# A decoder layer: rotary query products ahead of the scores, weight loads in parts, key rows spread by DMA, and the last tile's softmax in two halves

### What is the reference?

```python
q_c, kv_c = q @ W_dq, kv @ W_kvc                   # q: normalised x, kv: ctx_2048
q_nope = (q_c @ W_uq).reshape(b, lq, H, HD)         # H = 16, HD = 128
q_rope = _rope((q_c @ W_qr).reshape(b, lq, H, R), lq)   # R = 64
k_nope, v = (kv_c @ W_uk).reshape(b, lk, H, HD), (kv_c @ W_uv).reshape(b, lk, H, HD)
k_rope = _rope(kv_c @ W_kr, lk)
scores = (einsum(q_nope, k_nope) + einsum(q_rope, k_rope)) * scale
scores = where((k_ids <= seg_id) & (k_ids >= seg_id - 8), scores, NEG)
out = einsum(softmax(scores), v).reshape(b, lq, H * HD) @ W_o

x = x + self_attention(layernorm(x), weight_qkv, weight_out)      # causal, 16 heads of 16
x = x + cross_attention(layernorm(x), ctx_2048, itok)             # the lines above
x = x + ternary_ffn(layernorm(x), weight, bias)                   # quantised rows, ternary weights
```

### What was edited?

- On TensorE both groups of rotary query products stand ahead of the scores of tile i.
- The cross weights, the context and `w_o` (in four parts) are loaded over steps 1 to 14 of stage A, and tile 0 of x in two halves by two queues.
- The key rows `kvn` are turned by 4 transposes per group in place of 32 matmuls of 64x64; ScalarE copies each half, and a DMA writes it into the other half of the partitions.
- GpSimd rotates key groups 2 and 3; VectorE keeps groups 0 and 1.
- Steps 15 to 17 of stage B have an order of their own (`step_end`): tile 15's mask, maximum, subtraction, exponential, sums and normalisation run in two halves of the heads, half 0 on GpSimd and half 1 on VectorE; the last result is added on VectorE.

```diff
-def softmax_on_vector(i):
-
-
-    return i == NT - 1
+def last(t):
+
+    return t == NT - 1
+
+
+def masks_of(t):
+
+    return NT + 1 if t >= NT - 1 else t + 1
...
+        def heads_in(tile, p, width, half):
+
+            heads = half_heads(half)
+            return tile[:, p, heads.start * width:heads.stop * width].rearrange("p (h k) -> p h k", k=width)
+
+        def half_heads(half):
+            return slice(0, H) if half is None else slice(HP * half, HP * half + HP)
+
+        def submax(eng, t, p, width, maxed, exped, done, half=None):
...
+            eng.dma_start(xall[rows[0], 0, :], x_cols[0][0:NPT // 2]).then_inc(x_first, 16)
...
-            def load_cross_weights():
-                eng.dma_start(cos_t[:, :], cos_c).then_inc(in_cross_w, 16)
...
-                for dst, src in ((wuq_t[:, :, :], w_uq_t), (wuk_t, w_uk_t), (wuv_t, w_uv_t), (wo, w_o)):
-                    eng.dma_start(dst, src).then_inc(in_cross_w, 16)
...
+            def load_weights(i):
+
+                if i == 1:
+                    eng.dma_start(cos_t[:, :], cos_c).then_inc(in_cross_w, 16)
+                    eng.dma_start(sin_t[:, :], sin_c).then_inc(in_cross_w, 16)
+                    eng.dma_start(sin_q[:, :], sin_q_c).then_inc(in_cross_w, 16)
+                if i == 2:
+                    for s in range(2):
+                        eng.dma_start(wq_rope[:, :, R * s:R * (s + 1)], w_qr_pairs[s]).then_inc(in_cross_w, 16)
+                if i == 3:
+                    eng.dma_start(wk[:, :, 0:KVC], w_kvc.rearrange("(k p) c -> p k c", p=P)).then_inc(in_cross_w, 16)
+                    eng.dma_start(wdq[:, :, :], w_dq.rearrange("(k p) c -> p k c", p=P)).then_inc(in_cross_w, 16)
+                    eng.dma_start(wkvc_t[:, :], w_kvc_t).then_inc(in_cross_w, 16)
+                    eng.dma_start(wkr[:, :], w_kr).then_inc(in_cross_w, 16)
+                if i == 4:
+                    eng.dma_start(wuq_t[:, :, :], w_uq_t).then_inc(in_cross_w, 16)
+                if i == 5:
+                    eng.dma_start(wuk_t, w_uk_t).then_inc(in_cross_w, 16)
+                if i == 6:
+                    eng.dma_start(wuv_t, w_uv_t).then_inc(in_cross_w, 16)
+                if 7 <= i < 7 + NG:
+                    load_ctx(i - 7)
+                if 11 <= i < 15:
+                    eng.dma_start(wo_parts[:, i - 11, :, :], wo_heads[i - 11]).then_inc(in_wo, 16)
...
+            def spread_rows(g):
+                eng.wait_ge(kvn_out, g + 1)
+                t = slice(GT * g, GT * (g + 1))
+                for b in range(BPT):
+                    eng.dma_start(kvn[rows[1 - b], t, b, :], kvn[rows[b], t, b, :]).then_inc(kvn_spread[g], 16)
+
             def step_a(i, p):
                 if live(i + 3) and i >= 0:
                     load_x(i + 3, 1 - p)
-                if i == 1:
-                    load_cross_weights()
-                if 4 <= i < 4 + NG:
-                    load_ctx(i - 4)
+                load_weights(i)
...
                 if i == -1:
+                    spread_rows(0)
                     spread_keys(1)
-                if i in (0, 1):
-                    spread_keys(i + 2)
+                if i == 0:
+                    spread_rows(1)
+                    spread_keys(2)
+                    spread_rows(2)
+                    spread_rows(3)
...
+            def rope_keys(g):
+
+                done = 3 * (g - 2)
+                eng.wait_ge(k_out, g + 1)
+                own, other = kall[KVC:, 0, GT * g:GT * (g + 1), :], k_sw[KVC:, g % 2, :, :]
+                for part, table in ((own, cos_t), (other, sin_t)):
+                    rot = part.rearrange("p t (b k) -> p (t b) k", b=BPT)
+                    need(eng, k_pool, done)
+                    eng.tensor_tensor(rot, rot, table[KVC:, None, :].to_broadcast([R, GT * BPT, N]), ALU.mult).then_inc(k_pool, 1)
+                    done += 1
+                eng.wait_ge(k_pool, done)
+                eng.tensor_tensor(own, own, other, ALU.add).then_inc(k_pool, 1)
+                eng.wait_ge(k_pool, done + 1)
+                eng.sem_inc(k_rot, 1)
+
             def step_b(i, p):
                 if i == -2:
                     inverse_root(0, p, b_mean, mv, ve, b_var, rstd, b_rstd)
                 if live(i - 2):
                     inverse_root(i - 2, p, c_mean, mv3, ve3, c_var, rstd3, c_rstd)
+                    if last(i):
+                        submax(eng, i, p, N, b_max, b_exp, b_diff, 0)
                     inverse_rms(i - 2, p)
+                    if last(i):
+                        normalise(eng, i, p, N, b_rec, b_pt_ps, 2, b_norm, 0)
                     biased(i - 2, p)
-                if live(i - 3):
+                if live(i - 3) and not last(i - 3):
                     add_feed_forward(i - 3, 1 - p)
-                if live(i) and not softmax_on_vector(i):
+                if live(i) and not last(i):
                     submax(eng, i, p, N, b_max, b_exp, b_diff)
...
+                if i == -1:
+
+                    eng.wait_ge(b_rstd, 3)
+                    eng.wait_ge(k_rot, 2)
+                    rope_keys(2)
+                    rope_keys(3)
+                if live(i) and not last(i):
                     normalise(eng, i, p, N, b_rec, b_pt_ps, 2, b_norm)
...
-            eng.dma_start(xall[:, 0, :], x_cols[0]).then_inc(x_in[0], 16)
+            eng.dma_start(xall[rows[1], 0, :], x_cols[0][NPT // 2:NPT]).then_inc(x_first, 16)
...
             def key_rows_out(g):
                 eng.wait_ge(kvn_ps, g + 1)
-                eng.activation(kvn[:, GT * g:GT * (g + 1), :, :], group_kvnp, ACT.Copy).then_inc(kvn_out, 1)
+
+                for b in range(BPT):
+                    final = eng.activation(kvn[rows[b], GT * g:GT * (g + 1), b, :], group_kvnp[rows[b], g % 2, :, :], ACT.Copy)
+                final.then_inc(kvn_out, 1)
...
+            def contexts_of(t, p, half):
+
+                eng.wait_ge(b_c_ps, t + 1 + half)
+                need(eng, b_y_ps, t - 1)
+                for odd in range(2):
+                    src = bank[odd][:, 0:2 * P] if half else quad[:, 2 + odd, 0:2 * P]
+                    final = eng.activation(ctxo[:, p, 4 * half:4 * half + 4, :].rearrange("p (h odd) t -> p odd h t", odd=2)[:, odd, :, :],
+                                          src.rearrange("p (h t) -> p h t", h=2), ACT.Copy)
+                final.then_inc(b_c, 1)
...
+            def step_end(i, p):
+
+                if last(i):
+                    p_t(i - 1, 1 - p, 0)
+                    p_t(i - 1, 1 - p, 1)
+                    exps(i, p, N, CROSS_SCALE, b_diff, b_norm, b_exp, 0)
+                    squares(i - 2, p)
+                    contexts(i - 1, 1 - p)
+                    exps(i, p, N, CROSS_SCALE, end_diff, b_norm, b_exp, 1)
+                    scaled(i - 2, p)
+                    x_q_t(i - 2, p)
...
-                    for b in range(BPT):
-                        for a in range(2):
-                            last = eng.matmul(group_kvnp[rows[a], j, b, :], kall[rows[0], 0, GT * g + j, N * b:N * b + N],
-                                              ident[rows[0], 0:KVC], start=True, stop=True)
-                last.then_inc(kvn_ps, 1)
+                    final = eng.transpose(group_kvnp[:, g % 2, j, :], kall[rows[0], 0, GT * g + j, :], ident[rows[0], 0:KVC])
+                final.then_inc(kvn_ps, 1)
...
             def weigh_b(t, p):
                 if t % GT == 0:
-                    eng.wait_ge(kvn_out, t // GT + 1)
+                    eng.wait_ge(kvn_spread[t // GT], 32)
                 eng.wait_ge(b_pt, 2 * t + 2)
 
-                eng.wait_ge(b_masked, upto(t + 2))
+                eng.wait_ge(b_masked, masks_of(t + 1))
...
+            def weigh_half(t, p, half):
+
+                eng.wait_ge(b_pt, 2 * t + 1 + half)
+                if half == 0:
+                    eng.wait_ge(b_masked, masks_of(t))
+                pv = pt[:, p, 512 * half:512 * half + 512].rearrange("p (h odd q) -> p h odd q", odd=2, q=P)
+                for b in range(BPT):
+                    for odd in range(2):
+                        dst = bank[odd][:, 0:2 * P] if half else quad[:, 2 + odd, 0:2 * P]
+                        for s in range(2):
+                            final = eng.matmul(dst[rows[s ^ odd], :].rearrange("p (h b q) -> p h b q", h=2, b=BPT)[:, :, b, :],
+                                              kvn[rows[s], t, b, :], pv[rows[s], :, odd, N * b:N * b + N], start=True, stop=True)
+                final.then_inc(b_c_ps, 1)
...
                 if heads_of[0] == 0:
                     eng.wait_ge(b_c, t + 1)
 
                     eng.wait_ge(b_qc, upto(t + 4))
+                    need(eng, c_x2, t)
+                elif last(t):
+                    eng.wait_ge(b_c, t + 2)
...
+            def step_end(i, p):
+
+                if last(i):
+                    scores_b(i, p)
+                    turn_p(i - 1, 1 - p, 0)
+                    turn_p(i - 1, 1 - p, 1)
+                    weigh_b(i - 1, 1 - p)
```

(100 more changed lines are left out.)

159 lines of the change are left out of this document (92 added, 67 removed).

### What did one profiled run look like?

One profiled execution on the slowest core, in us unless ns is written; L12 is line 12 of the kernel. 1 busy time (PEld: TensorE's weight loads), 2 busy tenths in 40 slices (PEclk: granted clock), 3 DMA queues, 4 the chain that ended last, 5 costly groups with the idle time before them and its releaser, 6 DMA issues. The chain is left out here.

```text
span 376.1 us, 14440 instructions
## 1 busy us (share of the span) xinstructions
PE 329.7 (88%) x6076; PEld 277.9 (74%) x6076; DVE 285.5 (76%) x585; ACT 160.8 (43%) x351; POOL 163.8 (44%) x214
## 2 busy tenths in 40 slices
PE   6949799998999999699999999999999999996661
PEld 5838677786877478688888897888889788875440
DVE  1557968786865377978889889889888988898713
ACT  1433444453534844145336335533633553364211
POOL 1433444444434210655455555655455565444202
PEclk9988999999999999899999999999999999999976
DMA  4592344111011242243033213303311330320000
GB/s 138 159 364 106 88 126 131 46 46 49 27 38 39 58 111 66 53 99 71 9 80 85 53 39 84 85 4 86 86 42 47 85 72 2 73 70 18 1 14 28
DMA packets 19199, 27.08 MB, mean 72 GB/s; under 512 B 5248, under 2 KB 15040, under 8 KB 19008
## 3 DMA queue, kind: packets, MB, share of 16 engines
q1 hardware_dynamic: 18572, 25.95, 25.2%
q10 hardware_dynamic: 564, 0.21, 0.2%
HBM read 12.53 MB, written 4.19 MB: 44 GB/s over the span
## 5 line engine op out<-in xcount | busy, mean ns | idle before, releaser
L273 POOL TENSOR_TENSOR sd<-sm,mx 128x512 f32<-128x512 f32 (+1 forms) x31 | 45.4, 1465 | 67.1 <-DVE mx L1019 67.1
L281 POOL TENSOR_TENSOR pn<-pe,ri 128x512 f32<-128x512 f32 (+1 forms) x31 | 45.4, 1464 | 54.2 <-DVE ri L1029 54.2
L899 PE MATMUL bank<-wvo,ctxo 128*128 128x256 f32 x256 | 63.4, 395 | 2.3 <-ACT ctxo L591 2.3
L899 PEld LDWEIGHTS bank<-wvo,ctxo 128*128 128x128 f32 x256 | 47.2, 194 | 9.8 <-ACT ctxo L591 3.8
L602 ACT ACTIVATE hsq<-late 128x256 f32<-128x256 f32 x16 | 6.7, 417 | 78.4 <-DVE late L1006 78.4
L864 PE MATMUL quad<-kall,qq 64*64 64x64 f32 x2048 | 35.4, 224 | 2.7 <-DVE qq L1113 2.3
L406 POOL TENSOR_TENSOR ve<-mv,ln_eps 128x1 f32<-128x1 f32 x48 | 12.6, 263 | 57.0 <-DVE mv L1001 57.0
L864 PEld LDWEIGHTS quad<-kall,qq 64*64 64x64 f32 x2048 | 33.0, 138 | 4.8 <-issue 3.2
L843 PE MATMUL bank<-qct,wq_rope 96*128 96x128 f32 x256 | 35.5, 283 | 0.4 <-ACT qct L586 0.4
L664 PE MATMUL bank<-xt,wqkv 128*128 128x128 f32 x256 | 34.6, 291 | 0.6 <-ACT xt L476 0.6
L843 PE MATMUL bank<-qct,wq_latent 96*128 96x128 f32 x256 | 33.9, 275 | 0.0
(11 more groups left out here) (111 smaller groups left out, 626.0 us busy)
## 6 DMA issues: line engine op xcount, KB each, us to landing
q_sw<-q_sin SPq DMA_DIRECT2D x64, 128.0 KB, 2.3
qq<-w_o SPq DMA_DIRECT2D x1, 2048.0 KB, 12.1
x_dram<-x SPq DMA_DIRECT2D x16, 128.0 KB
xall<-x_dram SPq DMA_DIRECT2D x16, 128.0 KB, 2.4
out<-res SPq DMA_DIRECT2D x16, 128.0 KB, 2.1
xall<-x SPq DMA_DIRECT2D x15, 128.0 KB
kall<-kall SPq DMA_DIRECT2D x8, 128.0 KB, 2.3
wqkv<-w_qkv_t SPq DMA_DIRECT2D x3, 256.0 KB, 5.3
```

The lines of the kernel that those rows point to most:

```text
L273: eng.tensor_tensor(sd[:, p, 0:m].rearrange("p (h k) -> p h k", h=H), sm[:, p, 0:m].rearrange("p (h k) -> p h k", h=H), mx[:, p, :, None]. ...
L281: eng.tensor_tensor(pn[:, p, 0:m].rearrange("p (h k) -> p h k", h=H), pe[:, p, 0:m].rearrange("p (h k) -> p h k", h=H), ri[:, p, :, None]. ...
L899: last = eng.matmul(b_y, ctxo[:, p, h, :], wvo[:, h, :], start=h == 0, stop=h == HP - 1)
```

### What were the times without the change?

| what | value |
|---|---|
| three runs | 380.15, 380.7, 382.66 us; median 380.7 |
| profiled execution | 378.23 us, span 376.1 us, mean granted clock 0.968 |
| TensorE (PE) busy | 329.7 us, 88% |
| VectorE (DVE) busy | 285.5 us, 76% |
| ScalarE (ACT) busy | 160.8 us, 43% |
| GpSimd (POOL) busy | 163.8 us, 44% |
| rotation of a query half (L1107), 32 instructions | 688 ns each; VectorE idle before them 10.1 us in all, 9.9 on TensorE |
| statistics (L998), 32 instructions | VectorE idle before them 14.5 us, 9.1 on loads of x |
| GpSimd subtraction of 128x512 or 128x1024 (L273) | 1465 ns mean |
| scores (L864), 2048 small matmuls | 35.4 us |

### What was predicted before the run?

TensorE and VectorE were taken to bound a stage B step together, each full but for one short wait. The gains 7.4 + 5 + 1 + 3 + 4 = 20.4 us take 380.7 to about 360.3 us, range 354 to 367.5.

### What happened to the run time?

| | before | changed |
|---|---|---|
| runs of the first comparison | 377.59 to 382.66 us, median 380.42 | 360.48 to 367.24 us, median 361.09 |
| ratio | | 0.95, 95% interval 0.9431 to 0.957 |
| second comparison, on another occasion | median 377.63 us (7 runs) | median 360.8 us (4 runs), ratio 0.9545, interval 0.9488 to 0.9602 |

The kernel is faster by 19.3 us in the first comparison and by 16.8 in the second, by the medians; by its ratio the second is 17.2 us. The prediction was 360.3 us. The medians here hold all runs of a kernel, the ratios leave out slow ones, those more than 1.5% above the fastest run of the same kernel.

A forecast was written before the change was run, and what follows sets the result against it.

The forecast's parts named there:

- five terms: Predicted gains: stage B reorder 7.4 us, weight loads 5, first tile 1, between the stages 3, end 4; sum 20.4 us.
- the weight loads in parts: Early stage A: loading cross weights in parts should remove 5 us of stall, slow products and VectorE's wait for x.
- the reorder: Stage B: both rotary products ahead of the scores fill TensorE, gaining 0.57 us a step, 7.4 us over 13 steps.
- the first tile: Start of the kernel: tile 0 of x in two halves lands perhaps 1 us earlier.
- the key groups: Between the stages: VectorE sheds two key groups, TensorE some small matmuls, GpSimd takes the rotation mostly while idle; 3 us.
- the end: Tile 15's scores to its weighing's end: halves over two engines cut 15.6 us to 11.5, so 4 us less.
- the stall of 3.8 us: Stage A: TensorE stalls 3.81 us amid the scores, coinciding with the loads of all cross weights at once.
- the products at the lower clock: Stage A: products after the stall take 3.78 us where 2.05 is usual, so 1.7 more.
- the wait for x: Stage A: a VectorE wait for x, taken as part of the same disturbance as TensorE's stall; no size of its own.
- the feed-forward tail behind it stays: End of the kernel: the feed-forward tail behind tile 15's weighing stays, so it adds nothing to the 4 us.

### Why was the prediction right, and where its steps missed?

The total was right: 360.3 us predicted, 361.09 measured. Of its five terms one had the wrong sign, one (the weight loads in parts) counted a gain that was largely given back, and three had the right mechanism with a wrong size. The misses largely cancelled, and that is luck. Predicted were 20.4 us in sum; the traces of the kernels with one part put back show 10.4 for the reorder, 1.6 for the weights, -3.1 for the first tile, 2.1 for the key groups and 6.6 for the end. That is 17.6 us, and the spans of the two kernels differ by 17.5.

**The main cause is the place of the second rotary query group in stage B.** The prediction said that VectorE's wait ahead of the rotation of the second query half made the mask late, and the mask made TensorE wait ahead of the weighing (the product of the softmax with the key rows). The mechanism is shown. With the group alone put back behind the scores the kernel took 372.44 us as the median of four runs that lie far apart, against 360.8 for the full change and 377.63 before, on the same chip. By the ratios that is 8.9 us of the 17.2 gained there; between the masks of tile 0 and tile 15 of the trace it is 10.4 us. Both waits came back, TensorE loaded the weights of the weighing just as the mask ended, and its idle time from tile 2 to tile 15 went from 0.9 us to 9.2 with its busy time unchanged.

**The size of that term failed: 0.57 us for 13 steps, 7.4 us.** It took the idle time of the matmuls ahead of the weighing. The weight loads ahead of the same matmuls had been idle for 0.73 us, and the step fell by that: a usual step of stage B went from 13.12 to 12.40 us. From the mask of tile 0 to that of tile 15 the reorder is worth 10.4 us (193.2 - 182.7), all of it in 14 steps; the first two gain 1.1 and 1.0 us, the others 0.7 on average. So the gap has to be read from the weight loads when they come ahead of the matmuls, and the steps counted to the last one with queries of a next tile.

**Weights in parts: 5 us predicted, 1.6 to 2.7 measured, and not clear of the spread of the runs.** The prediction counted the stall of 3.8 us, the products at the lower clock and the wait for x as gained for good. With all weights loaded at once again the kernel took 362.67 us, 1.9 us above the changed kernel by the medians and 2.7 by the ratios. The first three tiles of stage A lose 3.7 us by that, now by a wait of 4.35 us for x on VectorE, but the next twelve win 2.1: with the loads in parts the DMA engines are busy for 0.41 of that time in place of 0.23, and TensorE is idle for 8.0 us in place of 5.7. The step that failed is that removing a collision ends its cost; most of it was spread over stage A.

What the stalls are, the traces show, though the profile names no releaser. All 30 stalls of 0.5 us or more of this kind in stage A of eight traces, the 3.81 us included, come when TensorE has started 193 or 194 instructions above a multiple of 256, and end 1.18 to 1.60 us after a packet of the instruction queue has landed. The Trainium skill, on the page "Runtime: NRT & Kernel Launch", section "Instruction fetch mechanics", says that each sequencer fetches its instructions by a DMA queue of its own, in blocks of 16 KiB (256 instructions), while it executes, and that the cost of crossing into the next block is mostly hidden. The traces agree with the queue and the blocks: it has 48 packets with 0.79 MB, which is 16 KiB each. They do not agree that the crossing is hidden here, with up to 1.9 us for a crossing under the loads in parts. From tile 3 to 15 there are five stalls of 0.5 us or more with the loads in parts, 4.4 us in sum, and two with them at once, 2.2 us; that difference is about the 2.1 us given back. That a block lands late because of the weights in flight is argued from this and from the 420 GB/s during the 3.81 us; no run changed the traffic alone.

**The first tile in two halves: 1 us gained was predicted, and it costs 1.5 us at the arrival and about 3 us at the first mask.** With one transfer in its place, the first statistics start at 6.00 us in place of 7.48, and the first mask at 13.24 in place of 16.37. About half of the 3 us is TensorE's clock: it is at 1.2 GHz for most of the first products, 3.45 us for 16 matmuls that take 2.05 at 2.4 GHz. So it was in five of six profiles with two halves. The wait ahead does not tell which: after 2.60 us the products ran at the higher level, after 2.29 and 2.31 in two others at the lower. This term was guessed without a row, and it is the only step whose sign is wrong.

**The key groups: 3 us predicted, 2.1 measured.** With the old key rows and VectorE rotating all groups, tile 0 to tile 2 of stage B takes 25.3 us in place of 22.4, as foreseen, but the handover between the stages is 0.8 us shorter. GpSimd pays 1.27 us for each rotation that costs VectorE 0.69. VectorE's rotary sum beside it took 2.27 us in place of 1.23, and GpSimd's next operation 2.13 in place of 1.27. The Trainium skill, "SBUF — State Buffer", section "SBUF: two separate sides", says that a VectorE instruction with two inputs from SBUF and a GpSimd instruction that reads SBUF exclude each other by a lock held for the whole instruction; the 2.27 us agree with it, as that sum ends 1.08 us after GpSimd's operation and takes 1.23 alone.

**The end: 4 us predicted, 5.8 to 6.6 measured.** The part up to the end of tile 15's weighing was right, 11.6 us where 11.5 was estimated and 15.6 stood before. The step that missed is that the feed-forward tail behind it stays: it went from 18.1 to 15.1 us. With the old end alone put back the kernel took 366.61 us, and TensorE was at the lower clock again: after a wait of 3.22 us the weighing took 1.99 us, where the same rows take 1.09 at the higher level, and after 1.13 us more the first 8 matmuls of the projection took 3.78. In the kernel before they took 3.70, where 8 take 1.95 otherwise. In halves TensorE waits less, 0.29 us ahead of the projection, whose 16 matmuls take 3.72 us in one piece. The Trainium skill, "TensorE: Matmul & The Clock Gate", section "Part 1: The HAM clock gate", says that the clock of TensorE follows how busy it has been; the trace agrees, with a granted clock of 0.69 in the last 18 us of the old end and 0.80 in the last 15 of the new one.

### What carries over to other kernels?

When two engines are both nearly full, look for the one short wait in each that feeds the other: moving one group of query products, 1.16 us of TensorE, ahead of the scores, which needn't precede them, gave 0.7 us a step and 10.4 us over 14 steps, with no work removed. Read such a gap from the weight loads as well as from the matmuls. A burst of loads that stalls an engine once for 4 us may be nearly as cheap as the same bytes spread over the whole stage. When an engine with very many small instructions stops without a releaser, count its instructions up to the stall and look at the packets of the instruction queue. A load split over two queues is not earlier by itself: look at the arrival in the trace.

### What was not expected of the hardware?

- TensorE stopped in the middle of a group of independent small matmuls, for 3.81 us while the DMA engines moved about 420 GB/s and for up to 1.89 us under 120 GB/s. Each of the 30 stalls of 0.5 us or more stands at the same place of a block of 256 instructions and ends 1.18 to 1.60 us after a 16 KiB packet of the instruction queue landed.
- Two halves of a 128 KB transfer, one in each of two queues, arrived at 7.22 to 7.60 us in six profiles; the whole in one queue at 6.39 and 6.00 in two.
- The lower clock level came back with the old end, around the same waits of 3.22 and 1.13 us, at the same place as in the kernel before. It can be read as a part of that order's price.
- A VectorE sum of 1.23 us took 2.27 beside a rotation on GpSimd, and GpSimd's next rotation then took 2.13 us in place of 1.27.
